# First attention: the two transfers of the previous row's keys and values are issued ahead of the exponent

### What does this kernel compute?

```python
def _stride_mask(S, stride, causal):
    i = jnp.arange(S)[:, None]
    j = jnp.arange(S)[None, :]
    strided = j % stride == 0
    if causal:
        strided = strided & (j <= i)
    return strided | (j == i) | (j == i - 1)
...
attn = jnp.einsum('bhid,bhjd->bhij', q, k) * scale      # 12 heads of 16
attn = jnp.where(mask[None, None], attn, -jnp.inf)
a = jax.nn.softmax(attn, axis=-1)
out = jnp.einsum('bhij,bhjd->bhid', a, v)
...
h = h + _L0_attn_ref(_layernorm(h, axis=-1), L0_attn_qkv_w, L0_attn_qkv_b, L0_attn_out_w, L0_attn_out_b)
```

### What was edited?

The two issues and their two waits go from the stage `heads` of tile u to the end of the stage `qkv` of the same tile. The stage `exp` of tile u - 1 stands between the two places, as does the copy of the transposed queries of tile u.

```diff
                     copy(QKV[i][:, 0:2 * D], PS[:, 2, 0:2 * D]).then_inc(qk_taken, 1)
                     act.wait_ge(v_done, u + 1)
                     copy(QKV[i][:, 2 * D:3 * D], PS[:, 3, 0:D]).then_inc(v_taken, 1)
+                    if u > 0:
+                        act.wait_ge(qk_taken, u + 1)
+                        act.wait_ge(v_taken, u + 1)
+                        for a, b in ((0, 112), (112, 127)):
+                            act.dma_start(QKV[i][a + 1:b + 1, 3 * D:5 * D], QKV[i][a:b, D:3 * D])\
+                                .then_inc(prev_loaded[i], 16)
                 elif stage == "heads" and u > 0:
                     act.wait_ge(qT_done, u)
                     wait(act, s_done, u - 2)
                     copy(qT[i], PS[0:96, 4, 0:C * P].rearrange("p (c t) -> p c t", c=C)).then_inc(qT_ready, 1)
-
-                    act.wait_ge(qk_taken, u + 1)
-                    act.wait_ge(v_taken, u + 1)
-                    for a, b in ((0, 112), (112, 127)):
-                        act.dma_start(QKV[i][a + 1:b + 1, 3 * D:5 * D], QKV[i][a:b, D:3 * D]).then_inc(prev_loaded[i], 16)
                 elif stage == "exp" and u > 0:
                     act.wait_ge(s_ready, u)
```

### What does the profiler show before the change?

How to read it: one execution, slowest core, us unless ns; L and a number is a source line. 1 busy time by engine, 2 the same in 40 slices (tenths; PEclk the granted TensorE clock), 3 DMA queues, 4 the chain that set the end, 5 groups by cost and what they waited for, 6 DMA issues and landing times.

```text
span 1077.5 us, 19704 instructions
## 1 busy us (share of the span) xinstructions
PE 799.5 (74%) x6019; PEld 681.8 (63%) x6020; DVE 484.3 (45%) x1548; ACT 302.3 (28%) x833; POOL 440.0 (41%) x700
## 2 busy tenths in 40 slices
PE   4888787219999598986999989886700799999400
PEld 3766575119999477874777778776600799999300
DVE  2655665401221479883457665666230121222155
ACT  1222222004333145441333343342000233333100
POOL 0333343263332445421345453545147333333575
PEclk9999899559999679885567685885555799999855
DMA  6326420046663512100000000000032466665033
GB/s 196 110 74 185 140 73 23 24 127 179 181 180 100 159 34 61 34 2 1 1 2 1 2 2 1 1 2 1 1 106 74 137 178 181 180 179 167 27 84 82
DMA packets 49779, 88.64 MB, mean 82 GB/s; under 512 B 10030, under 2 KB 33254, under 8 KB 49576
## 3 DMA queue, kind: packets, MB, share of 16 engines
q1 hardware_dynamic: 34696, 61.21, 19.1%
q0 software_dynamic: 12480, 23.37, 7.4%
q10 hardware_dynamic: 2528, 3.12, 1.0%
HBM read 66.35 MB, written 18.19 MB: 78 GB/s over the span
## 4 chain that ended last, share of the span: by engine, by line
PE 62%; DVE 12%; POOL 11%; issue 8%; ACT 3%; DMA 2%; ACTq 2%; SPq 0%; POOLq 0%; DVEq 0%
PE banks L871 12%; PE banks L856 8%; PE banks L862 5%; POOL tokens_by_expert L764 4%; PE banks L1397 4%; PE banks L360 4%; PE banks L371 3%; POOL scratch L1941 3%; PE banks L1481 3%; PE banks L1022 2%; PE banks L1424 2%; ACTq L501 2%; PE banks L1468 2%; PE banks L1426 2%; PE banks L1507 1%
## 5 line engine op out<-in xcount | busy, mean ns | idle before, releaser
L885 ACT ACTIVATE scratch<-banks,scratch 128x128 f32<-128x128 f32 x360 | 99.4, 376 | 230.0 <-PE banks L862 230.0
L871 PE MATMUL banks<-w_sb,scratch 128*128 x720 | 132.5, 334 | 0.0
L871 PEld LDWEIGHTS banks<-w_sb,scratch 128*128 128x128 f32 x720 | 115.4, 190 | 7.0
L833 POOL DMA_DIRECT2D results_by_expert<-scratch x60 | 32.6, 544 | 189.4 <-DVE scratch L906 189.4
L906 DVE TENSOR_TENSOR scratch<-banks,rows_sb 128x192 f32<-128x192 f32 x60 | 21.5, 358 | 180.0 <-PE banks L871 180.0
L856 PE MATMUL banks<-scratch,w_slots 128*128 128x128 f32 x720 | 92.8, 280 | 0.0
L856 PEld LDWEIGHTS banks<-scratch,w_slots 128*128 128x128 f32 x720 | 87.7, 196 | 0.1
L476 ACT ACTIVATE scratch<-banks 96x256 f32<-96x256 f32 (+3 forms) x117 | 42.0, 371 | 143.6 <-PE banks L366 72.7
L845 PE MATMUL banks<-consts_sb,scratch 128*128 128x128 f32 x60 | 17.2, 287 | 81.8 <-DMA scratch<-tokens_by_expert 81.8
L1577 ACT ACTIVATE scratch<-banks 96x256 f32<-96x256 f32 (+6 forms) x105 | 41.1, 396 | 130.8 <-PE banks L1383 42.6
L1120 ACT ACTIVATE scratch<-banks,scratch 96x260 f32<-96x260 f32 (+3 forms) x97 | 53.3, 601 | 58.8 <-PE banks L1022 27.5
(11 more groups left out here) (263 smaller groups left out, 1699.2 us busy)
## 6 DMA issues: line engine op xcount, KB each, us to landing
w_slots<-in_w SPq DMA_DIRECT2D x60, 288.0 KB, 3.0
w_slots<-in_w SPq DMA_DIRECT2D x180, 96.0 KB, 2.8
w_sb<-in_w SPq DMA_DIRECT2D x12, 576.0 KB, 4.1
scratch<-in_x_feat SPq DMA_DIRECT2D x16, 384.0 KB, 3.1
scratch<-tokens_by_expert POOLq DMA_DIRECT2D x60, 96.0 KB, 2.2
results_by_expert<-scratch POOLq DMA_DIRECT2D x60, 96.0 KB, 1.9
tokens_by_expert<-zero SPq DMA_DIRECT2D x4, 864.0 KB, 4.7
scratch<-scratch ACTq DMA_DIRECT2D x16, 168.0 KB, 2.4
```

The source lines that it names most:

```text
L871: mm = pe.matmul(PS[:, 6 + k2, 0:D], HIDT[k2][:, k], W2[:, bass.ds(e, 1), k].rearrange("p a d -> p (a d)"), start=k == 0, stop=k == FFK - 1)
L885: last = act.activation(HIDT[k2][:, n], PS[:, 2 + 2 * k2 + n // PAIRS_FF, n % PAIRS_FF * P:(n % PAIRS_FF + 1) * P], func, bias=bias[k2][:, ...
```

### How long did it take before?

| | before |
|---|---|
| median of 3 runs | 1077.74 us (1077.46 to 1078.16) |
| the profiled execution: its own time | 1079.32 us |
| the profiled execution: its span | 1077.5 us |
| mean granted TensorE clock | 0.791 of full speed |
| PE busy | 799.5 us (74%) |
| DVE busy | 484.3 us (45%) |
| ACT busy | 302.3 us (28%) |
| POOL busy | 440.0 us (41%) |
| ACTq L501 in the chain that ended last | 2% of the span |
| first and last issue of L501 | 26.8 and 181.4 us |

### What did the forecast say?

The first attention's chain of waits, 9.85 us a round through ScalarE's queue, was taken as the bound. Sixteen rounds at 0.75 us make 12 us, less one for end rounds: 1077.7 + 11 = 1088.7 us, range 1081 to 1094.

### What happened to the run time?

Change in run time: +0.98%.

| | before | after |
|---|---|---|
| median of 8 runs each | 1077.95 us | 1089.34 us |
| ratio, 95% interval | | 1.0098 (1.0075 to 1.012) |
| the profiled execution: its own time | 1079.32 us | 1089.30 us |
| the profiled execution: its span | 1077.5 us | 1087.5 us |
| mean granted TensorE clock | 0.791 | 0.790 |

The change costs 1.0%, some 10.6 us by the ratio and 11.4 us between the medians. It removes or adds no instruction. The spans differ by 10.0 us, and 9.1 of them are there when the first attention ends: its last copy of logits starts at 200.69 us before and at 209.77 us after. These are that row in the timeline of before and then in that of after.

What follows compares the result with a forecast made beforehand.

Steps and rivals of the forecast that it cites:

- The direction and the total: Whole kernel: slower, from 1077.7 to 1088.7 us; chances 0.85 slower, 0.07 within 0.2%, 0.08 faster.
- The order of the chain: First attention's round: copy of v, both issues (1.41 us), exponent 1.4 us late, its transpose, then copy of transposed exponents.
- the loss in each round: First attention: copy of transposed exponents starts at 163.15 to 163.3 instead of 162.48, losing 0.7 to 0.8 us.
- TensorE's own queue: Possible part, unsized, of the 0.61 us from the exponent's end to the end of its transpose.
- rounds at the ends: First attention's end rounds: other waits hide the loss there, so 1 us comes off the 12 us.
- The earlier transfers: Sums of previous keys come earlier, but next round's softmax has over 5 us to spare: no gain.
- The rivals: Experiments' other causes, no chances given: transfers disturb other work; waits on ScalarE's copies cost; exponent's delay is always paid.
- The strongest way to the other side: Transpose slack absorbs the exponent's delay; copy of exponents gains 0.6 us in most rounds: about 1070 us; faster had chance 0.08.

### Why was the prediction right, and where its sum was off?

**The main cause.** The change puts 1.41 us of transfer issuing into ScalarE's in-order queue ahead of the exponent, where there was a hole of only 0.14 us. The exponent then starts 1.62 us behind the copy of v instead of 0.14. At the old place the same 1.41 us stood behind the exponent and ran while TensorE transposed it, and the copy of the transposed exponents started 1.80 us behind the copy of v. Now exponent, transpose and copy come one after the other behind the issues: 1.62 us, then 0.31 us of exponent and 0.42 us to the copy, 2.35 us in all. A normal round of the first attention is 10.40 us long instead of 9.85. Put another way, the exponent could have come 1.80 - 0.31 - 0.42 = 1.07 us behind the copy of v for nothing, 0.93 us later than it did; the change makes it 1.48 us later, and the 0.55 us beyond that are paid.

**The direction and the total** were forecast as measured: 1088.7 us against 1089.34, a ratio of 1.0098 (1.0075 to 1.012). The order of the chain was forecast as well: the exponent was to come 1.57 us behind the copy of v and came 1.62 us behind it.

**The term that was mis-sized** is the loss in each round, put at 0.75 us and measured at 0.55 us. The prediction took the 0.61 us from the exponent's end to its transpose's end, plus 0.15 us for the copy to start, less a little for TensorE's own queue. With TensorE standing idle in wait for the exponent, the transpose ends 0.38 us and the copy starts 0.42 us behind the exponent's end. The rest of the old 0.61 us was TensorE finishing other matmuls, which now is done before. The prediction did say that part of it may have been TensorE's own queue; it took off too little. Fifteen exponents have issues ahead of them, and at 0.55 us these make 8.3 us.

**What made up the total** was not in the sum: it took one microsecond off for rounds at the ends, and those lost more than the others. Between the profiles the first exponent is 2.3 us later: 1.4 us by its own issues, and 0.9 us because the very first two issues (0.61 and 1.35 us) now hold up the copy of the queries, for which TensorE waits 1.40 us. The next twelve rounds lose 3.0 us, the last three 3.8 us, which comes to 9.1 us at the end of the attention. In those last three, two have issues ahead of the exponent, 1.1 us; 1.7 us are an embedding that took 3.90 us instead of 2.23, as TensorE's clock was granted at half, 1.2 GHz, where it was 2.4 GHz before the change; 0.9 us are the projections of the next round, which took 5.48 us instead of 4.55 beside a granted clock of 0.66 instead of 0.84. The twelve rounds lost only 3.0 us because the profile of before has a round of 12.40 us, in which one issue took 1.87 us and the clock fell, and because in both kernels one pair of rounds is bound by something else: beside a burst of weight loads a shifting transfer landed 9.6 us (9.9 after) behind its issue, and the two rounds took 24.75 us before and 24.81 after. Here the change cost nothing. That the total came out within 1 us of the forecast is thus partly luck: the price of a round was 0.2 us too high, 3 us in fifteen rounds, and the start of the stage and the clock, which the sum left out, made up for it.

**The earlier transfers** were said to be worth nothing, as their reader, the softmax of the next round, has over 5 us to spare. In the normal round the conclusion holds, by a smaller margin: the transfers are read by GpSimd's multiply (163.81 to 164.83 us before), and the softmax on VectorE reads its products at 169.14, 4.3 us later. In the pair of rounds beside the weight loads the softmax did wait for that multiply, but the transfer landed late there in both kernels, and the pair was as long.

**The rivals.** With the two waits alone moved ahead the kernel took 1078.97 us, ratio 1.0007 (0.9991 to 1.0022): they are not it. With the transfers issued at the new moment, but from SyncE's queue, with the loads of the image pairs kept ahead of them, it took 1070.58 us, ratio 0.9912, with a normal round of 9.82 us: neither the early bytes nor the waits are the cause, and ScalarE's queue time is. With one of the two issues ahead and the other at the old place there was no loss in the total, ratio 0.999 (0.9975 to 1.0005), although the exponent came 0.62 us later than before: that is within the 0.93 us to spare. Its normal round was still 0.22 us longer, as VectorE's normalised row tile took 0.64 us instead of 0.38. With a third issue ahead, the exponent came 2.12 us later than before and the round grew by 1.17 us; 2.12 - 0.93 gives 1.19. With both issues right behind the exponent, but ahead of the copy of the queries, the exponent was on time and the kernel still took 1082.72 us, ratio 1.0034 (1.0021 to 1.0048), as the copy of the exponents came 0.2 us later. Together: issue time on ScalarE is free while it fits into what the copy of the exponents waits for anyway, and what goes beyond is paid in full.

**The strongest way to the other side**, in which freeing the copy of the exponents gains 0.6 us a round and the kernel runs at 1070 us, was no way: with ScalarE freed of all issuing the scores did start 0.7 us earlier, but the round was 9.82 us, since TensorE's next transposes wait for VectorE's normalised row tile and start 2.6 us behind the copy of v, as before. VectorE's path from the exponent to that tile ends within 0.1 us of TensorE's before the change and after it (2.51 and 3.05 us behind the copy of v), so a shorter path over the copy alone could have gained only about 0.1 us a round. The run came to 1070.58 us on another path, its quiet rounds. How much of that gain comes from the issues having left ScalarE and how much from the loads' new order was not tried.

The Trainium skill, "Trainium Kernel Development and Optimization", section Key Constraints, says that issuing from several engines at once saves only the sequencer's issue time, as all queues run on the same 16 DMA engines. This case agrees, with a median from issue to landing of 2.3 us from SyncE's queue and 2.3 us from ScalarE's. That issue time, 1.41 us a round, was here what set the normal round.

### What carries over to other kernels?

A transfer costs its issuing engine queue time, here 1.4 us for two and about as much for 64 rows (0.53 us) as for 112 (0.54 us). Place the issues where the engine would stand waiting for another engine anyway, behind the instruction that feeds the longest reply, and ahead of it only as far as that reply has time to spare. Before moving an issue off one queue onto another, look at what that queue does behind it: the same two issues on SyncE's queue cost 4% until the loads were put ahead of them. And price a hold on the path also by what it does to TensorE's idle time: normal rounds that were 0.55 and 1.17 us longer (two and three issues ahead) cost 10.6 and 30 us in all. Of the 30 us, fifteen rounds explain 17.6, and most of the rest is the clock.

### What did the runs show of the hardware?

- Two transfers issued back to back from ScalarE's queue held it for 0.54 and 0.83 us, three for 0.53, 0.61 and 0.85 us; the last was the longest although it moves 15 rows against 112. Single issues stretched to 1.87 us.
- TensorE's granted clock fell most often in the kernel with the most idle time in a round. The embedding's twelve matmuls took 2.23 us at 2.4 GHz and up to 3.90 us where the clock was at 1.2 GHz for most of them. With 0.94 us of idle time ahead of the scores (before) or 1.04 us ahead of the transpose and 0.24 us ahead of the scores (after), two of the 13 embeddings behind 30 us were slowed in either kernel; with 1.68 and 0.24 us (three issues ahead), seven of 14 were. Some 2 to 4 us ahead of three of the four slowed ones of before and after, TensorE had stood idle for 1.98, 2.76 and 2.31 us at a stretch; the fourth came in an ordinary round, and what sets it apart from the rounds ahead of it is not shown. The Trainium skill, "TensorE: Matmul & The Clock Gate", Part 1, describes these two levels, set by how busy TensorE has been; the rows agree on the levels, and on the cause as far as these counts go.
- VectorE's subtract-and-multiply of 128x192 took 0.38 us alone and 0.64 us when GpSimd's addition of 128x192 had started 0.07 us ahead of it (one issue ahead, one at the old place); it ended 0.12 us behind GpSimd's end. In the changed kernel the same instruction started 0.65 us behind the start of GpSimd's multiply of 128x384, 0.18 us before that one's end, and took 0.38 us as if alone. The Trainium skill, "SBUF — State Buffer", section "SBUF: two separate sides", has the two engines share a pair of ports under an exclusive lock, for VectorE instructions of certain forms, so that the later waits for the earlier. The first pair of rows would fit a wait and the second does not; what slowed the instruction was not tried.
